# Six local attention and feed-forward layers in one software pipeline: another order of every engine's work

### What is the reference?

```python
x = layernorm(x + linear_attention(x))               # 8 sequences of 256 tokens, 128 wide
y = x
for i in range(6):
    y = attn_layer(shift_tokens(y), ...) + y         # 16 heads of 64; window of 32 and the window before it
    y = ffn_layer(shift_tokens(y), ...) + y          # layer norm, W1 (128 to 2*341), a * gelu(gate), W2
x = layernorm(x + y)

def attn_layer(x):
    q, k, v = split(x @ Wqkv)
    q, k = rotary(l2norm(q) * qs), rotary(l2norm(k) * ksc)
    return merge_heads(softmax(8 * q @ k2.T + mask) @ v2) @ Wo
```

### Which lines change?

The order of the jobs changes on five engines, and with it their ages and PSUM banks. No instruction is added or taken away, and none has another shape. On TensorE the turn begins at another place of the cycle; apart from that, `F0` goes behind `S1`, `F2` before `F1`, and `V0`, `V1` change places around `PT0` and `xf`. `S0`, `q1` and `M` among others get other banks; `kT0` now has the banks 6 and 7 that `qT0` writes just before it, where `qT0` had the banks 2 and 3. On ScalarE `keys(1)`, the copy `evk1`, goes before `exponentials(0)` and the load of the gelu table; `gelu(2)` goes to the end of the turn; `square(0, 0)` goes behind `normalised()`; the weight copies for `k` and for `W2` move. The orders of VectorE, GpSimd and of the copies of the values into windows change as shown. In the diff the tables of ages, of bank widths and of who frees which job are left out.

```diff
@@ -73,25 +73,25 @@
           "V1": "eV1", "B1": "mu1", "V0": "eV0", "T": "st", "z": "ez", "D0": "eD"}
 TURNS0 = max(AGE0.values()) + 1
 
-PE_JOBS = [("AV0", 2), ("PT1", 0), ("q0", 4), ("xnT", 6), ("qT0", 2), ("k0", 0), ("kT0", 6), ("AV1", 2), ("S0", 4),
-           ("q1", 2), ("qT1", 6), ("F0", 0), ("kT1", 4), ("F1", 1), ("F2", 7), ("S1", 2), ("k1", 4), ("M0", 6),
-           ("Y", 7), ("M1", 6), ("PT0", 0), ("V1", 2), ("xf", 7), ("V0", 0)]
...
+PE_JOBS = [("AV1", 2), ("S0", 6), ("q1", 2), ("qT1", 4), ("kT1", 0), ("F2", 7), ("F1", 6), ("S1", 4), ("F0", 3),
+           ("k1", 0), ("M0", 2), ("Y", 7), ("M1", 2), ("V0", 4), ("PT0", 0), ("xf", 7), ("V1", 2), ("AV0", 0),
+           ("PT1", 2), ("q0", 4), ("xnT", 0), ("qT0", 6), ("k0", 0), ("kT0", 6)]
...
 BANK_OF = dict(PE_JOBS)
...
-FIRST = ("q0", "k0", "V1")
...
+FIRST = ("q0", "k0", "V0")
 TURNS = max(AGE.values()) + 1
 LN_LAG = 2
 
@@ -375,8 +375,8 @@
                                 at = (w - 1) * WINDOW
                                 sp.dma_start(v4[r:r + KEYS, t, w, :], v_sb[at:at + KEYS, t, c]).then_inc(v_in[t], 16)
 
+                windows(0)
                 windows(1)
-                windows(0)
 
             turns(sp, turn, next_layer)
 
@@ -903,34 +903,34 @@
 
                 gelu(1)
                 gelu(0)
-                gelu(2)
                 act.preload_act_table_set(EXP_SET)
                 ffn_weights()
                 query_weights()
                 square(1, 1)
+                exponentials(1)
                 key_weights()
-                exponentials(1)
+                values(0)
                 weights(0)
                 output_weights()
-                result_weights()
                 values(1)
-                values(0)
                 guesses()
                 outputs(0)
                 centred()
                 weights(1)
+                normalised()
                 square(0, 0)
-                normalised()
                 queries(0)
+                result_weights()
                 square(0, 1)
                 keys(0)
+                value_weights()
                 outputs(1)
-                value_weights()
                 square(1, 0)
                 queries(1)
+                keys(1)
                 exponentials(0)
                 act.preload_act_table_set(GELU_SET)
-                keys(1)
+                gelu(2)
 
             turns(act, turn)
 
@@ -1209,20 +1209,6 @@
                                                                  ALU.add, ALU.add)
                         ins.then_inc(done["ya"], 1)
 
-                square_sums(0, 1)
-                scores(0)
-                rotate(1, 0)
-                denominators(0)
-                square_sums(1, 0)
-                gated(1)
-                gated(0)
-                gated(2)
-                scores(1)
-                rotate(1, 1)
-                result()
-                square_sums(1, 1)
-                attended()
-                denominators(1)
                 layer_stats()
                 clamped()
                 roots()
@@ -1230,6 +1216,20 @@
                 rotate(0, 0)
                 square_sums(0, 0)
                 rotate(0, 1)
+                square_sums(0, 1)
+                scores(0)
+                rotate(1, 0)
+                square_sums(1, 0)
+                denominators(0)
+                gated(2)
+                gated(1)
+                gated(0)
+                scores(1)
+                rotate(1, 1)
+                result()
+                square_sums(1, 1)
+                attended()
+                denominators(1)
                 chain_back()
 
             turns(dve, turn)
@@ -1325,9 +1325,6 @@
                         nc.gpsimd.tensor_tensor(prob[:, t], prob[:, t], rden[:, t, :].unsqueeze(2).to_broadcast([P, HEADS, KEYS]),
                                                 ALU.mult).then_inc(done[name], 1)
 
-                half_sums(0, 1)
-                add(0, 0)
-                normalise(1, 1)
                 half_sums(1, 0)
                 add(0, 1)
                 weigh(0)
@@ -1339,7 +1336,10 @@
                 normalise(0, 0)
                 normalise(0, 1)
                 half_sums(0, 0)
+                normalise(1, 1)
+                half_sums(0, 1)
                 normalise(1, 0)
+                add(0, 0)
 
             turns(pool, turn)
```

More of the change, by code:

```diff
@@ L74 @@
 TURNS0 = max(AGE0.values()) + 1
-PE_JOBS = [("AV0", 2), ("PT1", 0), ("q0", 4), ("xnT", 6), ("qT0", 2), ("k0", 0), ("kT0", 6), ("AV1", 2), ("S0", 4),
-           ("q1", 2), ("qT1", 6), ("F0", 0), ("kT1", 4), ("F1", 1), ("F2", 7), ("S1", 2), ("k1", 4), ("M0", 6),
-           ("Y", 7), ("M1", 6), ("PT0", 0), ("V1", 2), ("xf", 7), ("V0", 0)]
-AGE = {"AV0": 2, "PT1": 2, "q0": 0, "xnT": 3, "qT0": 1, "k0": 0, "kT0": 1, "AV1": 2, "S0": 1, "q1": 0, "qT1": 1,
[8 rows of a table removed]
-BANKS = {"AV": 2, "PT": 2, "q": 2, "xnT": 1, "qT": 2, "k": 2, "kT": 2, "S": 2, "F": 1, "M": 1, "Y": 1, "V": 2, "xf": 1}
-BANK_OF = dict(PE_JOBS)
[L90 to L93, removed]
-FIRST = ("q0", "k0", "V1")
+PE_JOBS = [("AV1", 2), ("S0", 6), ("q1", 2), ("qT1", 4), ("kT1", 0), ("F2", 7), ("F1", 6), ("S1", 4), ("F0", 3),
+           ("k1", 0), ("M0", 2), ("Y", 7), ("M1", 2), ("V0", 4), ("PT0", 0), ("xf", 7), ("V1", 2), ("AV0", 0),
+           ("PT1", 2), ("q0", 4), ("xnT", 0), ("qT0", 6), ("k0", 0), ("kT0", 6)]
+AGE = {"AV1": 3, "S0": 2, "q1": 1, "qT1": 2, "kT1": 2, "F2": 4, "F1": 4, "S1": 2, "F0": 4, "k1": 1, "M0": 3, "Y": 4,
[8 rows of a table added]
+BANKS = {"AV": 2, "S": 2, "q": 2, "qT": 2, "kT": 2, "F": 1, "k": 2, "M": 1, "Y": 1, "V": 2, "PT": 2, "xf": 1, "xnT": 1}
+BANK_OF = dict(PE_JOBS)
+FREED = {"AV1": "evO1", "S0": "ms0", "q1": "rq1", "qT1": "evq1", "kT1": "evk1", "F2": "st2", "F1": "st1", "S1": "ms1",
+         "F0": "st0", "k1": "rk1", "M0": "xm", "Y": "ya", "M1": "xm", "V0": "evv0", "PT0": "evp0", "xf": "xn",
+         "V1": "evv1", "AV0": "evO0", "PT1": "evp1", "q0": "rq0", "xnT": "evxn", "qT0": "evq0", "k0": "rk0",
+         "kT0": "evk0"}
+FIRST = ("q0", "k0", "V0")
 TURNS = max(AGE.values()) + 1
```

### What does the profiler show before the change?

How to read it: one execution, slowest core, us unless ns; L and a number is a source line. 1 busy time by engine, 2 the same in 40 slices (tenths; PEclk the granted TensorE clock), 3 DMA queues, 4 the chain that set the end, 5 groups by cost and what they waited for, 6 DMA issues and landing times.

```text
span 1893.9 us, 76848 instructions
## 1 busy us (share of the span) xinstructions
PE 1784.0 (94%) x32960; PEld 1303.5 (69%) x32960; DVE 1350.3 (71%) x2080; ACT 1147.6 (61%) x1419; POOL 1269.5 (67%) x740
## 2 busy tenths in 40 slices
PE   8999788899999999999999999999999999999984
PEld 5777445667777777777777777777777777777763
DVE  4566666667877777777777777777777777777754
ACT  5444355556666666666667665666666576666652
POOL 0000287678787787878787787878788787877840
PEclk9999989999999999999999999999999999999997
DMA  3000012232213141222323122321312322131310
GB/s 134 1 0 1 1 44 72 58 102 61 64 46 80 42 141 43 65 60 52 115 59 84 42 71 54 114 70 42 83 42 75 108 59 67 45 81 42 81 46 23
DMA packets 67911, 116.84 MB, mean 62 GB/s; under 512 B 14304, under 2 KB 19552, under 8 KB 66272
## 3 DMA queue, kind: packets, MB, share of 16 engines
q1 hardware_dynamic: 67808, 115.66, 22.6%
HBM read 20.18 MB, written 1.05 MB: 11 GB/s over the span
## 4 chain that ended last, share of the span: by engine, by line
PE 78%; ACT 8%; issue 7%; POOL 4%; DVE 1%; SPq 0%; DMA 0%; ACTq 0%; POOLq 0%; DVEq 0%
PE psum L564 26%; PE psum L394 11%; PE psum L604 9%; PE psum L610 8%; PE psum L585 8%; PE psum L628 3%; ACT kTs L772 3%; PE psum L492 2%; ACT qTs L762 2%; PE psum L576 2%; POOL t L1298 2%; PE psum L471 2%; PE psum L622 2%; PE psum L459 2%; ACT L932 1%
## 5 line engine op out<-in xcount | busy, mean ns | idle before, releaser
L564 PE MATMUL psum<-cur,xs 128*128 128x512 f32 x1152 | 562.5, 612 | 8.5 <-DVE t L1106 3.7
L1298 POOL TENSOR_TENSOR t<-t 128x1024 f32<-128x1024 f32 x192 | 451.8, 2364 | 0.0
L1319 POOL TENSOR_TENSOR t<-t,nrm 128x1024 f32<-128x1024 f32 x192 | 365.7, 1916 | 85.1 <-DVE shift L1140 85.1
L1308 POOL TENSOR_TENSOR sums<-sq 128x512 f32<-128x512 f32 x192 | 245.4, 1278 | 211.2 <-ACT sq L744 211.2
L1104 DVE TENSOR_TENSOR t<-psum,rot_l 128x1024 f32<-128x1024 f32 x192 | 234.7, 1223 | 204.0 <-PE psum L394 154.5
L744 ACT ACTIVATE sq<-psum 128x1024 f32<-128x1024 f32 x192 | 196.8, 1025 | 248.1 <-PE psum L564 244.6
L564 PEld LDWEIGHTS psum<-cur,xs 128*128 128x128 f32 x1152 | 199.5, 193 | 165.5 <-issue 150.4
L1106 DVE TENSOR_TENSOR t<-psum,rot_l 128x1024 f32<-128x1024 f32 x192 | 233.3, 1215 | 0.0
L604 PEld LDWEIGHTS psum<-pT,v 64*64 64x64 f32 x12288 | 188.6, 135 | 50.3 <-issue 50.3
L394 PEld LDWEIGHTS psum<-ident,t 128*128 128x128 f32 x1536 | 177.6, 142 | 64.7 <-issue 58.1
L1325 POOL TENSOR_TENSOR prob<-prob,rden 128x1024 f32<-128x1024 f32 x96 | 182.5, 1901 | 52.3 <-DVE rden L1161 52.2
(11 more groups left out here) (111 smaller groups left out, 2502.8 us busy)
## 6 DMA issues: line engine op xcount, KB each, us to landing
v<-v_sb SPq DMA_DIRECT2D x576, 128.0 KB, 2.4
v<-v_sb SPq DMA_DIRECT2D x288, 64.0 KB, 2.0
stage<-weights SPq DMA_DIRECT2D x5, 1561.5 KB, 8.0
stage<-weights SPq DMA_DIRECT2D x5, 1024.0 KB, 5.0
cur<-weights SPq DMA_DIRECT2D x1, 1561.5 KB, 10.1
cur<-weights SPq DMA_DIRECT2D x1, 1024.0 KB, 7.7
out<-x_state SPq DMA_DIRECT2D x2, 512.0 KB, 3.2
x_state<-x SPq DMA_DIRECT2D x1, 896.0 KB, 8.7
```

The costliest lines, as they stand in the source:

```text
L564: last = nc.tensor.matmul(pair[:, c:c + BANK], xs[:, n * P:(n + 1) * P], cur[:, at + c:at + c + BANK], start=True, stop=True)
L1298: nc.gpsimd.tensor_tensor(t1[:, t, half, :], t1[:, t, half, :], t2[:, half, :], ALU.add)\
L1308: nc.gpsimd.tensor_tensor(sums[:, half], src[:, :, 0, :], src[:, :, 1, :], ALU.add).then_inc(done[name], 1)
L1319: nc.gpsimd.tensor_tensor(r, r, n, ALU.mult).then_inc(done[name], 1)
```

### What were the times without the change?

| what | value |
|---|---|
| time, median of 3 runs | 1892.01 us (1889.65 to 1894.96) |
| profiled execution, its own time | 1895.7 us |
| span of the profile | 1893.9 us |
| busy: TensorE matmul / VectorE / ScalarE / GpSimd | 1784.0 / 1350.3 / 1147.6 / 1269.5 us |
| mean granted TensorE clock | 0.983 |
| share of the chain that ended last: TensorE / ScalarE / GpSimd / issue | 78% / 8% / 4% / 7% |

### What did the forecast say?

The prediction took TensorE to be the bound in the local layers. From 1892 us it took 33 for the S1 wait and added 7 for kT0 and 1 for weight copies: 1867 us, range 1855 to 1882 us.

### Did it help?

New time over old: 0.9971, so close to no change.

The changed kernel takes 1887.71 us (median of 9 runs, 1884.07 to 1890.22) against 1892.64 us before (9 runs, 1889.65 to 1897.15). The ratio is 0.9971, with a 95% interval of 0.996 to 0.9983: about 5 us are gained, where 25 were forecast. The profiled execution took 1884.58 us, its span is 1882.8 us.

The account below looks back on a forecast made before the run.

Parts of the forecast that it names:

- The wait in the middle of S1: Local layers, second mask matmul waiting for ScalarE's copy of the transposed keys: goes altogether, removing about 33 us.
- A new wait of kT0 for its banks: kT0 waits until qT0's copy leaves the shared banks: 0 to 0.3 us in each of 48 turns, likeliest about 7 us.
- The prediction's shorter length for this chain: ScalarE's three operations from xnT's end to qT0's copy: 2.3 us if each starts as soon as before, otherwise 2.61 us.
- What moves elsewhere costs 1 us: ScalarE's weight copies move from places with slack to others: 1 us added.
- The rival that the prediction named: Copy chain before kT0 entered later: 0.9 us more wait in each of 48 turns, 43 us, 1902 us; chance of slower 0.05.

### Why was the prediction wrong?

**The main cause.** The change shortened the ordinary turn of the pipeline, taken from one feed-forward output `Y` to the next, from 32.9 to 31.9 us, which is some 50 us over the 48 turns. It lost some 45 us of that again in two turns of each layer: the one in which the weights of the next layer are loaded, and the first one after the step to the next layer. With both losses undone and all else of the change kept, the kernel took 1842.06 us, against 1887.71 us with the change and 1892.64 us before.

**The wait in the middle of S1, the scores of the second half, goes: right, but undersized.** The prediction said that the second mask matmul would no longer wait for ScalarE's copy of the keys, once that copy went ahead of an exponential and of the 1.28 us table load, and put 33 us on it. TensorE's 33.2 us of waits for this copy are gone from the ordinary turns. The term was too small: the idle time was 0.74 us in a turn, but from the first mask matmul to the scores 1.43 us became 0.32 us, and the turn lost 1.0 us. With this copy alone moved in the kernel before, the time was 1840.22 us, 52.6 us less. So the whole steady gain comes from one moved line; the rest of the new order, without its two losses, adds nothing to it that was measured (1842.06 us).

**A new wait of kT0 for its banks, 7 us: cost nothing.** The prediction put 0 to 0.3 us a turn on the chain of three ScalarE operations that must empty the banks which kT0 (the transposes of the first half's keys) now shares with qT0 (those of its queries). kT0 starts 2.87 us after xnT, the transposes just before, and did so 2.89 us after them before the change. Its weight load waits 0.67 us for the last of the three, qT0's copy, but that copy ends while TensorE is at the last matmul of `k0`, so kT0 starts no later. Each operation began before the one ahead had quite ended. The prediction's shorter length for this chain, 2.3 us, comes to 2.4 us by its own rows (0.44 + 0.93 + 1.02 us); from the end of xnT to the end of qT0's copy 2.43 us were measured.

**What moves elsewhere costs 1 us: the step that failed.** It cost some 45 us. The prediction looked at the weight copies only, and read every engine's order as a circle, in which it does not matter where the turn begins. Two things happen between turns alone, and the change moved the work around both.

- *The load of the next layer.* SyncE issues it between two turns. The changed order of the window copies put it between the two halves of one instance's values, and the first half's copies, needed within 6 us, queued behind 2.7 MB of weights. ScalarE waited 6.7 us for them, TensorE 2.3 us for ScalarE, and five turns were 2.0 to 4.1 us longer, 17.9 us in all. By the Trainium skill, page "DMA: Bandwidth & Descriptors", section "Queues, rings and completion order", each DMA engine takes the descriptors of one ring in their order; the trace agrees, with these 6.7 us behind the load and none when the load came after. With only the order of the window copies put back, so that the load comes after both, the five turns took 31.9 us and the kernel 1865.16 us, 22.6 us less than with the whole change.
- *The jump back of the outer loop.* VectorE's turn now began with the batch-norm statistics, from which a short chain leads to TensorE. After each of the four jumps back VectorE stood 3.1 and 1.5 to 1.7 us idle with nothing to wait for, TensorE waited 2.9 to 3.0 and 0.9 to 1.2 us for what follows, and these turns took 37.9 to 39.2 us. The step to the second layer, which runs the same copies and the same table but comes to the loop's code without a jump, cost 0.7 us. With only the beginning of VectorE's turn put back, the turns took 32.3 to 32.5 us and the kernel 1860.15 us, 27.6 us less than with the whole change.

The stop at the jump is in every kernel; the change exposed it. From the end of the branch to VectorE's next instruction 2.73 to 2.94 us passed in the kernel before and 2.72 to 2.79 us in the changed one. Where the turn begins at its old place, the engine meanwhile runs a rotation that it had been given before the branch, and when that place alone is put back, at most 0.39 us of idle time are left; where it begins with the statistics, the engine has nothing in hand. Why the instructions stop is shown only in part: at the jump of which the timeline was read, the queue that brings instructions moved an 8 KB packet at 737.2, 739.7 and 742.1 us, and after each of the first two packets had ended it took 1.3 us until VectorE's next instruction, at 739.04 and 741.47. By the Trainium skill, page "Runtime: NRT & Kernel Launch", section "Instruction fetch mechanics", a taken branch to code outside the window held on chip stops the engine until that code has been fetched. The trace agrees in where the first stop stands: behind the branch at each of the four jumps back, and 0.05 us the fifth time, when the loop is left without one.

**How the misses added up.** The prediction's terms were 33 us gained, 7 us and 1 us lost; the runs showed some 50 us gained, nothing lost at kT0 and some 45 us lost elsewhere. The gain that was too small hid a part of the loss that was missed: with the loss alone put right, the same sum gives 1911 us.

**The rival that the prediction named** was a longer wait of kT0, to 1902 us. It played no part. The weight copies of ScalarE, which the change also placed anew, are no cause of the long turns: with the three moved copies (for the keys, the values and `W2`) put back these were 35.5 to 35.8 us at four of the loads and 38.5 to 39.2 us after the jumps, as with the change. That kernel took 1881.57 us, and whether the 6 us to the changed kernel are an effect of the copies was not settled.

### What carries over to other kernels?

Where an engine's work is a loop, its order is not a circle: look at what runs only between turns or at the jump back (a load on a shared queue, a stop of the engine), and let the loop jump where the engine still has work in hand or slack behind it. Let a large load follow the small copies in its queue that are needed next, and do not put it between them. And before a whole schedule is turned, try the one line that frees the wait which the profile names: here it was worth the whole gain.

### What did the runs show of the hardware that was not expected?

A short idle time of TensorE cost more than itself, since its granted clock fell behind it. The windows of the changed kernel around two long waits, one in a turn with the load and one after a jump back (columns: us, busy us of PE, PEld, DVE, ACT, POOL, then the granted clock, DMA share, GB/s):

```profile
669.20:671.47 2.27, 0.01 (x1) 0.03 (x1) 0.67 (x1) 2.18 (x3) 1.16 (x2) 1.00 0.00 0
671.47:675.00 3.53, 3.53 (x130) 3.47 (x131) 0.85 (x4) 1.31 (x4) 1.27 (x1) 0.57 0.00 0
...
742.00:744.66 2.66, 0.00 (x0) 0.03 (x1) 1.52 (x6) 2.38 (x6) 0.90 (x1) 1.00 0.01 3
...
747.16:750.70 3.54, 3.54 (x8) 1.41 (x7) 2.95 (x3) 1.02 (x1) 3.54 (x3) 0.53 0.00 0
```

After about 2.3 us without a matmul the clock was 0.57 in the next 3.5 us, and after 2.7 us and a second wait 0.53, near the lower of its two levels (1.2 of 2.4 GHz); in the next stretches, from 675.0 and 750.7 us, it was 0.95 and 1.00. So the weighted values `AV0` took 3.25 us instead of 2.07, and the matmuls of the projection `k0` 3.55 us instead of 1.88: 1.2 and 1.7 us on top of waits of 2.3 and 4.1 us. In the first turn with a load, where TensorE waited 1.97 us, `AV0` took 2.07 us and the turn lost 2.0 us instead of 3.9 to 4.1.

The wait that a profile shows before a matmul can be less than what it costs: 0.74 us of idle time between two matmuls that otherwise overlap was worth 1.0 us in each turn.

The jump back of the outer loop stops an engine's instructions without always showing as idle time. In all seven kernels traced here VectorE's next instruction came 2.70 to 2.97 us after the branch, ScalarE's 2.38 to 2.79 us and GpSimd's 0.20 us, and TensorE had waits of 2.8 us and more for what follows only in the three where VectorE had no work in hand at the branch.
